# One block for norm, choice of experts, sending of rows and shared expert; another order of the distance passes in the attention loop

**Profiler page.** One profiled execution on the slowest core, in us unless ns is written; L12 is line 12 of the kernel. 1 busy time (PEld: TensorE's weight loads), 2 busy tenths in 40 slices (PEclk: granted clock), 3 DMA queues, 4 the chain that ended last, 5 costly groups with the idle time before them and its releaser, 6 DMA issues. The chain is left out here.

```text
span 1357.5 us, 50726 instructions
## 1 busy us (share of the span) xinstructions
PE 1048.3 (77%) x18018; PEld 863.0 (64%) x18019; DVE 1067.9 (79%) x1953; ACT 826.6 (61%) x1507; POOL 752.5 (55%) x1020
## 2 busy tenths in 40 slices
PE   1399999999999999999999775376562999999500
PEld 1277777777777777777777564144342788888500
DVE  6589888988888898988898497854454788888588
ACT  5577777777777777777777334233331565666373
POOL 3455555555555555555555265577775577777600
PEclk9699999999999999999999955588896999999955
DMA  3311111111111111111111062021111322222074
GB/s 99 159 45 40 34 38 34 38 34 38 34 39 34 38 35 37 36 37 38 36 38 29 19 204 73 29 68 51 51 51 44 89 89 88 84 84 78 18 231 139
DMA packets 113455, 84.21 MB, mean 62 GB/s; under 512 B 17123, under 2 KB 107236, under 8 KB 113268
## 3 DMA queue, kind: packets, MB, share of 16 engines
q1 hardware_dynamic: 104692, 66.57, 17.9%
q0 software_dynamic: 8704, 16.87, 3.5%
HBM read 51.96 MB, written 32.45 MB: 62 GB/s over the span
## 5 line engine op out<-in xcount | busy, mean ns | idle before, releaser
L561 ACT ACTIVATE mapped_values<-ring_psum 128x512 f32<-128x512 f32 x256 | 152.8, 597 | 108.8 <-PE ring_psum L667 99.1
L301 POOL TENSOR_TENSOR logits<-logits,inverse_sums 128x512 f32<-128x512 f32 x128 | 136.6, 1088 | 129.4 <-DVE inverse_sums L511 129.4
L1121 POOL DMA_INDIRECT results_dram<-e_y,e_numbers x144 | 170.2, 1182 | 66.9 <-DVE e_y L1092 42.2
L667 PE MATMUL ring_psum<-value_map_parts,ctxT_parts 128*64 128x512 bf16 x1536 | 177.1, 380 | 0.0
L398 DVE TENSOR_TENSOR keys_and_queries<-ring_psum,bias_cols 128x512 f32<-128x512 f32 x256 | 159.0, 681 | 2.8 <-PE ring_psum L653 2.8
L1147 ACT ACTIVATE e_hidden<-e_up_psum,up_biases 128x256 f32<-128x256 f32 x288 | 112.8, 474 | 79.2 <-PE e_up_psum L1185 58.0
L1274 POOL DMA_INDIRECT slots_dram<-s_rows,s_index x128 | 129.4, 1011 | 54.1 <-issue 49.9
L490 DVE TENSOR_REDUCE row_maximum<-scores_and_gates_psum 128x8 f32<-128x512 f32 x128 | 82.5, 685 | 68.6 <-PE scores_and_gates_psum L681 66.8
L651 PE MATMUL ring_psum<-xT_parts,key_query_weight_parts 128*128 128x128 bf16 x512 | 94.5, 223 | 46.3 <-DVE keys_and_queries L398 43.3
L667 PEld LDWEIGHTS ring_psum<-value_map_parts,ctxT_parts 128*64 128x64 bf16 x1536 | 89.3, 110 | 64.0 <-issue 0.8
L721 PE MATMUL out_psum<-mapped_values,probs_turned_sb 128*64 128x128 f32 x2048 | 125.9, 276 | 0.7 <-ACT probs_turned_sb L556 0.7
(11 more groups left out here) (215 smaller groups left out, 3205.9 us busy)
## 6 DMA issues: line engine op xcount, KB each, us to landing
e_rows<-slots_dram SPq DMA_DIRECT2D x72, 129.0 KB, 2.1
c_results<-results_dram SPq DMA_DIRECT2D x16, 512.0 KB, 3.8
gate_sides_dram<-gate_sides SPq DMA_DIRECT2D x1, 4800.0 KB, 14.8
gate_sides_tile<-gate_sides_dram SPq DMA_DIRECT2D x256, 18.8 KB
x_tile<-in_x SPq DMA_DIRECT2D x64, 64.0 KB, 1.8
ctxT_tile<-in_ctxT SPq DMA_DIRECT2D x64, 64.0 KB
key_centres<-key_table_dram SPq DMA_DIRECT2D x64, 64.0 KB, 3.9
x_again<-in_x SPq DMA_DIRECT2D x64, 64.0 KB
```

The costliest lines, as they stand in the source:

```text
L301: pool.tensor_tensor(z[:, u, heads, :], z[:, u, heads, :], inv[:, u, heads].unsqueeze(2).to_broadcast([P, HP, S]), ALU.mult).then_inc(p_s, 1)
L561: act.activation(vp[:, n // 2, n % 2 * K4:(n % 2 + 1) * K4, :], ring[n % 3][:, :, :], ACT.Copy).then_inc(ve_s, 1)
L667: mm = pe.matmul(out, cT[:, u, cpart, toks], bmap[:, bpart, e * HP * P + n % 2 * BANK:e * HP * P + (n % 2 + 1) * BANK], start=(k == 0), st ...
L1121: pool.indirect_dma_start(results, bass.IndirectOffsetOnAxis(idn[:, q, k:k + 1], 0), y[:, q, k, :], None, bounds_check=2 * T * P - 1, oob_ ...
```

**Old kernel.**

| what | us |
|---|---|
| median of 3 runs | 1360.23 |
| profiled execution, its own time | 1359.29 |
| profiled execution, its span | 1357.5 |
| last operation of the attention block (VectorE) ends | 775.05 |
| first load of the norm block issued | 778.07 |
| first matmul of the rank sums follows the choice: TensorE idle or nearly so | 840 to 870 |
| last indirect DMA that sends rows issued | 1044.97 |
| first load of the routed block issued | 1049.86 |

**Task.**

```python
x = x + xattn(layernorm(x), ctx, ctx, boxes, ...)      # 16 heads of 64, gate from sines and cosines of log distances
x = x + ffn(layernorm(x), ...)

def ffn(x):                                            # x: 8192 x 128
    scores = sigmoid(x @ gate_w + bias)                # 8192 x 8
    top_scores, top_idx = top_k(scores, 2)
    top_scores /= top_scores.sum(-1) + 1e-6
    w = scatter(top_idx, top_scores)                   # 8192 x 8, two entries in each row
    eo = gelu(x @ up_w[e] + up_b[e]) @ down_w[e] + down_b[e]      # 128 -> 512 -> 128
    combined = sum over e of 0.1 * eo * w
    shared = 0.1 * (gelu(x @ sw_up + sb_up) @ sw_down + sb_down)
    out = shared + combined
    return out / (abs(out).max(-1) + 1e-6)
```

**Change tried.**

`norm_block`, `dispatch_block` and `shared_block` go; `middle_block` does their work, with all loops unrolled. The 16 groups are gathered in six chunks of 1, 1, 2, 4, 4 and 4 groups. For each chunk the experts are chosen and the places of rows are worked out, with the count of the chunks before carried in `base`; then its rows are sent, from 8 buffers in place of 2. The shared expert's work on group c is done beside the norm of group c + 4. The normed rows are made by ScalarE in place of VectorE, the low parts of the expert weights by VectorE in place of GpSimd, and the high part of the shared expert's hidden values by a second Gelu of ScalarE from PSUM in place of a cast on VectorE. In the attention loop the statistics of tile t+2 are taken between row maximum and subtraction, `clip` moves from odd tiles to the end of even tiles, `fractions` from the end of an odd tile to just after `keys_out`, and `logs` from after the exponential to before it.

```diff
 def body(t, u, i, first, last):                       # VectorE, attention
                     ...
+                if not beyond(t + 2 if isinstance(t, int) else t):
+                    tile_stats(t + 2, u, i + 1)
                 dve.wait_ge(mx_s, 2 * t + 2)
                 ...
                 dve.tensor_tensor(z[:, u, :, :]..., sc_ps, mx..., ALU.subtract).then_inc(sub_s, 1)
-                if not (isinstance(t, int) and t + 2 >= T):
-                    norm_stats(t + 2, u, i + 1)
-                if u == 1 and exists(i + 2):
-                    clip(i + 2)
+                if not beyond(t + 2 if isinstance(t, int) else t):
+                    mean_of(t + 2, u)
                 if not last:
                     keys_out(t + 1)
+                if u == 1 and exists(i + 2):
+                    fractions(i + 2)
                 dve.wait_ge(exp_s, t + 1)
                 ...
                 if not first:
                     add_out(t - 1, 1 - u, i - 1 + u)
-                if u == 1 and exists(i + 2):
-                    fractions(i + 2)
+                if u == 0 and exists(i + 2):
+                    clip(i + 2)
...
 def body(t, u, i, first, last):                       # ScalarE, attention
                 if not first:
                     probs_out(t - 1)
+                if u == 1 and exists(i + 2):
+                    logs(i + 2)
                 act.wait_ge(sub_s, t + 1)
                 act.activation(z[:, u, :, :], z[:, u, :, :], ACT.Exp, scale=DK ** -0.5).then_inc(exp_s, 1)
                 ...
-                elif exists(i + 2):
-                    logs(i + 2)
                 values_out(t)
...
+def middle_block(nc, w, d, x2d, slots, gates, T):
+    FIRST = (0, 1, 2, 4, 8, 12)
+    K = len(FIRST)
+    ENDS = FIRST[1:] + (C,)
+    NEXT = {1: 3, 4: 4, 8: 5}
+    LAG, R = 4, 8
...
+        @block.gpsimd
+        def _(pool):
+            def scatter(c):
+                pool.wait_ge(dest_s, chunk_of(c) + 1)
+                pool.wait_ge(rc_s, c + 1)
+                pool.wait_ge(id_s, c + 1)
+                hold(pool, w["held_pool"])
+                for q in range(Q):
+                    for k in range(2):
+                        pool.indirect_dma_start(slots, bass.IndirectOffsetOnAxis(dest[:, k, c * Q + q:c * Q + q + 1], 0),
+                                                row[:, c % R, q, k, :], None).then_inc(sent[c % R], 16)
...
+            for k in range(3):
+                inverse_deviation(k)
+            for c in range(C):
+                if c in NEXT:
+                    inverse_deviation(NEXT[c])
+                scatter(c)
...
+        @block.vector
+            for c in range(C):
+                if c in NEXT:
+                    for g in range(FIRST[NEXT[c]], ENDS[NEXT[c]]):
+                        statistics(g)
+                        means(g)
+                number_rows(c)
+                turned_low(c)
+                if c + 1 in ENDS:
+                    route(chunk_of(c))
+                if c + 1 == C:
+                    table()
+                if c == LAG - 1:
+                    expert_low(E)
+                if c >= LAG:
+                    if c - LAG < E:
+                        expert_low(c - LAG)
+                    hidden_low(c - LAG)
+                    if c > LAG:
+                        result(c - LAG - 1)
...
+        @block.scalar
+            def gelus(c):
+                ...
+                for j in range(FB):
+                    act.wait_ge(up_s, c * FB + j + 1)
+                    ...
+                    act.activation(hid[:, j % 2, :], ph[:, j % 2, :], ACT.Gelu, bias=...).then_inc(gl_s, 1)
+                    ...
+                    act.activation(hidp[:, j, 0, :], ph[:, j % 2, :], ACT.Gelu, bias=...).then_inc(gh_s, 1)
...
+        @block.tensor
+            turn(0)
+            for c in range(C):
+                if c + 1 not in ENDS:
+                    turn(c + 1)
+                logits(c)
+                if c + 1 in ENDS:
+                    ranks(chunk_of(c))
+                    if c + 1 < C:
+                        turn(c + 1)
+                if c >= LAG:
+                    shared(c - LAG)
+            for c in range(C - LAG, C):
+                shared(c)
```

More of the change, by code:

```diff
@@ L749, in _ @@
             outputs(T - 1, True)
[L752 to L880, removed]
-            run_pairs(act, C, body)
-        @block.tensor
-        def _(pe):
-            def turn(c, u):
-                pe.wait_ge(xn_s, c + 1)
-                if not (isinstance(c, int) and c < 2):
-                    pe.wait_ge(xl_s, c - 1)
-                    pe.wait_ge(xe_s, c - 1)
-                for q in range(Q):
-                    mm = pe.transpose(ps[:, u, q * P:(q + 1) * P], xn[:, u, q, :], w["ident"][:, :])
-                mm.then_inc(xT_s, 1)
-            pe.wait_ge(cst, 16)
-            turn(0, 0)
-            def body(c, u, i, first, last):
-                if not last:
-                    turn(c + 1, 1 - u)
-                pe.wait_ge(xe_s, c + 1)
-                for q in range(Q):
-                    cols = slice((c * Q + q) * E, (c * Q + q + 1) * E) if isinstance(c, int) else bass.ds(c * (Q * E) + q * E, E)
-                    mm = pe.matmul(pr[:, cols], xT[:, u, q * P:(q + 1) * P], gw[:, :], start=True, stop=True)
-                mm.then_inc(pr_s, 1)
-            run_pairs(pe, C, body)
@@ L1250, in shared_block, with raw, chunk_of, tiles_in @@
         block = c_.enter_context(nc.Block())
+        def raw(e):
+            return raw_shared[:, :] if e == E else raws[:, e * 2 * FB:(e + 1) * 2 * FB, :].rearrange("p t n -> p (t n)")
+        def chunk_of(c):
+            return max(k for k in range(K) if FIRST[k] <= c)
+        def tiles_in(k):
+            return slice(FIRST[k] * Q, ENDS[k] * Q), (ENDS[k] - FIRST[k]) * Q
+        def split_number(e):
+            return 1 if e == E else e + 2
+        def group(x, c):
+            return x[:, c * Q:(c + 1) * Q]
@@ new lines, in _ @@
+            load_x2(0)
+            sp.dma_start(gw[:, :], d["gate_w"]).then_inc(gate_ld, 16)
+            sp.dma_start(gb[:, :], d["gate_b"].partition_broadcast(P)).then_inc(gate_ld, 16)
+            sp.dma_start(below[:, :], d["numbers"].partition_broadcast(P)).then_inc(gate_ld, 16)
+            load_x2(1)
+            sp.dma_start(ids[:, :, :], d["ids"]).then_inc(ids_ld, 16)
+            load_x2(2)
+            load_x2(3)
+            load_expert(E)
+            sp.dma_start(w["up_bias"][:, :, :], d["up_b"]).then_inc(bias_ld, 16)
@@ L1257, in _ @@
+            sp.dma_start(w["down_bias"][:, :, :], d["down_b"].partition_broadcast(P)).then_inc(bias_ld, 16)
+            for c in range(4, C):
+                load_x2(c)
+                if c < 4 + E:
+                    load_expert(c - 4)
+            sp.dma_start(num[:, :], d["unit_numbers"].unsqueeze(0)).then_inc(tab_ld, 16)
+            sp.dma_start(bases[:, :], d["bases"].unsqueeze(0)).then_inc(tab_ld, 16)
             sp.wait_ge(pad_s, 2)
-            sp.wait_ge(step_s, 1)
+            sp.wait_ge(tab_s, 1)
@@ L1267, in _, with inverse_deviation @@
         def _(pool):
-            def body(c, u, i, first, last):
-                pool.wait_ge(num_s, 2 * (c + 1))
-                pool.wait_ge(row_s, c + 1)
+            def inverse_deviation(k):
+                tiles, n = tiles_in(k)
+                pool.wait_ge(agg_s, ENDS[k])
+                pool.tensor_scalar(var[:, tiles], mv[:, tiles, 1], LN_EPS, None, ALU.add).then_inc(var_s, 1)
+                pool.wait_ge(var_s, k + 1)
+                pool.tensor_tensor(rs[:, tiles], var[:, tiles], w["minus_half"][:, 0:1].to_broadcast([P, n]), ALU.pow).then_inc(pow_s, 1)
+                pool.wait_ge(pow_s, k + 1)
+                pool.tensor_tensor(shift[:, tiles], mv[:, tiles, 0], rs[:, tiles], ALU.mult).then_inc(mr_s, 1)
+                pool.wait_ge(mr_s, k + 1)
+                pool.tensor_scalar(shift[:, tiles], shift[:, tiles], -1.0, None, ALU.mult).then_inc(nm_s, 1)
+            def scatter(c):
+                pool.wait_ge(dest_s, chunk_of(c) + 1)
+                pool.wait_ge(rc_s, c + 1)
+                pool.wait_ge(id_s, c + 1)
                 hold(pool, w["held_pool"])
@@ L1273, in body @@
                     for k in range(2):
-                        pool.indirect_dma_start(slots, bass.IndirectOffsetOnAxis(index[:, u, k, q:q + 1], 0),
-                                                row[:, u, q, k, :], None).then_inc(sent[u], 16)
-            run_pairs(pool, C, body)
-            for u in range(2):
-                pool.wait_ge(sent[u], 16 * Q * C)
-        @block.scalar
-        def _(act):
-            def body(c, u, i, first, last):
-                if not (isinstance(c, int) and c < 2):
-                    act.wait_ge(sent[u], 16 * 2 * Q * i)
-                for k in range(2):
-                    ins = act.activation(row[:, u, :, k, 0:P], rows[:, at(c, Q), :], ACT.Copy)
-                ins.then_inc(row_s, 1)
-                for j in range(FB):
```

(188 more changed lines are left out.)

299 lines of the change are left out of this document (137 added, 162 removed).

**Predicted.** Between attention and routed experts, GpSimd was taken to bound the sending and a serial chain the part before. 1360 - 57 (new block) - 10 (attention) gave about 1293 us, range 1262 to 1322.

**After the run.** Faster: a run takes 4.4% less time than it did.

The kernel after takes 1299.46 us (median of 4 runs, 1297.68 to 1300.48); the kernel before took 1359.65 us over the 4 runs that stand beside them. The ratio is 0.9556, with a 95% interval from 0.954 to 0.9573: about 60 us less. The profiled execution has a span of 1298.6 us, against 1357.5.

The account below looks back on a forecast made before the run.

Parts of the forecast that it names:

- 57 us for the new block: Merged block of norm, choice, sending and shared expert: 207 us in place of 272, less ScalarE's stalls; 57 in the sum.
- the attention moves shorten the waits by 0.3 us a pair of tiles, 10 us in all: Attention loop: moved clip and earlier statistics shorten TensorE's waits for key copies, 0.3 us a pair over 32 pairs.
- the fractions delay the gated exponentials, which have slack: Attention loop: moved fractions delay the gated exponentials instead of the key copies; slack absorbs it, no cost counted.
- the sends bound the new block: New block: sending starts after the first small chunk, then 128 sends at 1.3 to 1.4 us, about 172 us.
- ScalarE's stalls eat 5 to 10 us: New block: ScalarE, with some 160 us of work, comes near the bound; its stalls may take 5 to 10 us.
- 207 before stalls: New block's length: 25 us start, about 172 us of sends, 10 us for the rest; 272 us before.
- the start costs 25 us: New block's beginning: loading, norm and choice of one group before the first send, estimated at 25 us.
- the other GpSimd steps and the end 10: New block: other GpSimd steps, the last landing and the end of the block, 10 us together.
- the way to be slower: New block becomes 285 us of short waits, fractions delay softmax 0.5 us a pair: 1388 us; slower by over 0.2%, chance 0.05.

**Why the prediction was right as a whole and wrong in its parts.**

The forecast was 1293 us (1262 to 1322) and faster; 1299.5 us was measured. The mechanisms that it named are there, but that the total came within 7 us is luck: two errors in the terms of the sum largely cancel. The forecast had 57 us for the new block and 10 us for the attention, the measurement has 27 and 32.

**The main cause of the measured gain.** A little more than half is the attention loop: with its four moves (statistics, clip, fractions and logs) alone in the old kernel the time fell from 1359.4 to 1327.0 us. There TensorE is the engine that sets the pace (650.8 of 655 us busy after, 641.7 of 680 before), and it stood 38.3 us waiting for VectorE's key copies. That sum of waits is gone. The rest, 27 us, is the block of norm, choice, sending and shared expert: 274.8 us before, 246.9 after. The rows are now sent while later groups are still normed and chosen: the first send goes out 18 us after the block's first load and not 97. How the gain splits between that and the block's other changes was not measured.

**Step: the attention moves shorten the waits by 0.3 us a pair of tiles, 10 us in all.** The mechanism was right and the size was off. The two waits of a pair were recorded as 0.87 + 0.48 = 1.35 us, and the change takes away both; the pair went from 22.30 to 21.09 us. The forecast named the clip and the earlier statistics and gave no working for its 0.3 us. What it missed is the worth of the statistics split: with the split alone the kernel took 1331.7 us against 1360.2, and the clip on top of it brought 1327.1. The subtraction waits for the row maximum in any case, and the 0.28 us of the statistics in between hardly move it: it begins 1.41 to 1.42 us after the row maximum with them, and began 1.33 us (odd tile) and 1.42 us (even tile) after it without them. The 0.28 us and the 0.16 us wait between statistics and mean left the path to the key copies in both tiles.

**Step: the fractions delay the gated exponentials, which have slack.** The delay is there, but the slack was too small, by 0.48 us a pair. Moved alone with the logs, the fractions gave 16.4 us (1343.1 us), as they no longer make the next row maximum late. On top of statistics and clip (1327.1 us) they gave nothing (1327.0 us with all four): the recorded wait of 0.36 us that was left goes, but GpSimd's scaling of the probabilities comes so late that TensorE's turning of them stretches, and the key matmuls behind it start 0.48 us later in one tile of two. Part of the gain of moving them is that the three passes of the fractions became shorter: at the end of an odd tile, where GpSimd's scaling runs, they took 1.11, 1.02 and 0.50 us on average, and where they are now 0.52, 0.40 and 0.57. The clip paid the opposite: at the end of the even tile it stands beside the scaling and takes 1.08 us in place of 0.42, in time that was idle. The Trainium skill, in "SBUF — State Buffer", section "SBUF: two separate sides", says that GpSimd and VectorE lock a shared pair of ports against each other for a whole instruction, for a VectorE operation in a two-port mode or, against a GpSimd operation that reads SBUF, with two inputs from SBUF. These rows agree for the first pass and the clip, which have two inputs from SBUF and take 0.59 and 0.65 us longer beside the scaling; for the second pass, with one input and 0.62 us longer, they don't show the mode that it ran in.

**Not in the forecast: a table load of ScalarE.** With the logs ahead of the exponential one of four loads a pair falls away (59 loads for the exponential became 31 between 80 and 735 us). The sum had no term for it and needed none: the kernel that keeps the four loads, with statistics and clip moved, is as fast (1327.1 us).

**Step: the sends bound the new block, and ScalarE's stalls eat 5 to 10 us.** The first half held: the sends keep their pace, 1.26 to 1.32 us each, with the 0.3 us of issue between them and eight buffers in place of two. Without the shared expert's work the last one starts at 943.2 us, 197 us after that kernel's first load of the block (746.3), and the block takes 206.6 us, where the forecast had 207 before stalls. The second half was mis-sized: the stalls came to 35 us, and they came as a wait of GpSimd for the places of the rows (16.94, 5.21 and 12.87 us), not as ScalarE being too busy. ScalarE was busy 151.9 us of 235, about what was counted (160), and it idled for handovers: every engine takes the new work in program order, so the choice of the last chunk stands behind the shared expert's work on earlier groups, with its waits between TensorE, ScalarE and VectorE. A group passes in 13 us where its 8 sends need 10.6, and 32 sends are left when the last choice is made at 937.5 us. With the shared expert's work three groups later, a change of one number (which moves the splitting of the expert weights too, but not past that choice), the choice came at 920.3 us and the kernel took 1287.6 us; without that work it came at 886.4 us and the kernel took 1264.6 us. A last chunk with fewer than 32 sends was not tried.

**Step: the start costs 25 us, and the other GpSimd steps and the end 10.** The start was shorter, 18.2 us from the first load to the first send. The end alone, from the last send's start to the routed experts' first load, was 9.7 us, and GpSimd's other steps between the sends took about 13 us more (763.44 to 979.37 us, less 35.0 us of waits and 127 sends of 1.32 us). So the start was counted 7 us too long, the sends 4 (172 us for 168), and this term 13 too short, and the three nearly cancel.

**Step: the way to be slower, a chain of short waits at half clock, 285 us long.** (With its 13 and 16 us that sum is 1389 us, not 1388.) The chain is there, but the block took 243.9 us from its first load to that of the routed experts. The granted clock over 745 to 980 us was 0.72 of 2.4 GHz on average, between its levels of 1.2 and 2.4 GHz, against 0.87 in the old kernel's stretch with the sends (877 to 1045 us) and 0.50 through its norm and choice. How much of the 13 us a group is owed to the lower clock was not separated.

**What to carry to other kernels.**

When one engine sets a loop's pace, add up its recorded waits over the whole loop: the sum (here 38.3 us) is the size of what a reorder of its partners can give (32.4 us came), and an operation that the reorder delays can take part of it back (0.48 us a pair here). A small operation put where its engine waits for its own last result cost next to nothing. Moves that each take part of the same waits don't add: 32.3 and 16.4 us alone, 32.4 together. When stages are merged so that a row of serial sends (here 128 of 1.3 us) starts earlier, ask when the input of the last of them is ready, not of the first, and put work that nobody waits for behind that in each engine's queue.

**What was not expected of the hardware.**

Eight buffers and an unrolled loop left the pitch of the indirect DMAs as it was: most sends of 128 rows keep GpSimd busy for 0.96 us in both kernels, and the next starts 1.26 us after it, with the same 0.30 us put to issue (1.32 us on average after). The same VectorE pass over 128x256 elements took 0.40 or 1.02 us on average, depending on whether GpSimd's scaling of the probabilities ran beside it. And a table load on ScalarE cost its 1283 ns and next to nothing more: in the old kernel the load at 399.10 us ended at 400.38, and the exponential began at 400.40.
